# A kernel of graph layers and routed experts: row carried by the expert results, beta added earlier, results loaded eight ahead, last additions on two engines

**Profiler page.** The page is one execution under the profiler, slowest core; times in us unless marked ns, Lnnn a source line. Parts: engine busy times, 40 slices in busy tenths (PEclk is TensorE's granted clock), DMA queues, the critical chain, the costliest instruction groups (busy, mean ns, idle before and its releaser), DMA issues.

```text
span 882.4 us, 16011 instructions
## 1 busy us (share of the span) xinstructions
PE 819.0 (93%) x4642; PEld 676.6 (77%) x4642; DVE 732.8 (83%) x2309; ACT 546.6 (62%) x1096; POOL 501.7 (57%) x506
## 2 busy tenths in 40 slices
PE   6999999999999999999999999959979999995972
PEld 4777887887787787787887888748969999994420
DVE  5789989989989999999998988958847777774797
ACT  5676765776675685685776675534424444444584
POOL 3365338328426535635644733825777777776696
PEclk9999999999999999999999999969989999998997
DMA  9425102201300300300210100122344333321773
GB/s 295 131 72 167 48 4 62 80 1 37 108 1 31 114 1 25 120 1 22 83 42 13 34 5 6 43 54 75 101 113 110 101 108 102 82 71 40 226 215 107
DMA packets 77215, 67.40 MB, mean 76 GB/s; under 512 B 8834, under 2 KB 63022, under 8 KB 77133
## 3 DMA queue, kind: packets, MB, share of 16 engines
q1 hardware_dynamic: 68272, 49.39, 19.9%
q0 software_dynamic: 8704, 16.93, 5.4%
q10 hardware_dynamic: 156, 0.07, 0.0%
HBM read 44.07 MB, written 23.28 MB: 76 GB/s over the span
## 4 chain that ended last, share of the span: by engine, by line
PE 77%; DVE 12%; SPq 4%; DMA 2%; POOL 2%; issue 2%; ACT 1%; POOLq 0%; ACTq 0%; DVEq 0%
PE bank L556 10%; PE bank L558 10%; PE bank L557 10%; PE bank L586 8%; PE bank L583 8%; PE bank L775 4%; PE bank L603 4%; PE bank L739 3%; PE bank L727 2%; PE bank L658 2%; PE bank L645 2%; PE bank L659 2%; DVE norm L1262 2%; SPq L344 2%; PE bank L747 2%
## 5 line engine op out<-in xcount | busy, mean ns | idle before, releaser
L455 POOL TENSOR_TENSOR halves<-h,halves 128x512 fp32r<-128x512 f32 x80 | 103.8, 1297 | 201.9 <-ACT halves L799 201.5
L470 POOL DMA_INDIRECT dispatched<-payload,slots x128 | 130.1, 1016 | 34.2 <-issue 34.2
L851 ACT ACTIVATE r_sb<-bank,bias_rz 128x512 f32<-128x512 f32 x80 | 54.7, 684 | 112.7 <-PE bank L558 112.7
L907 ACT ACTIVATE adj_raw<-bank 128x512 f32<-128x512 f32 x72 | 43.0, 597 | 106.6 <-PE bank L730 103.9
L799 ACT ACTIVATE halves<-bank 128x256 fp32r<-128x256 f32 (+1 forms) x188 | 93.0, 516 | 8.6 <-PE bank L747 8.0
L556 PE MATMUL bank<-halves,w_hh_hi 128*128 128x512 f32 x240 | 95.2, 397 | 1.4 <-POOL halves L455 1.4
L558 PE MATMUL bank<-halves,w_hh_hi 128*128 128x512 f32 x240 | 95.0, 396 | 0.0
L557 PE MATMUL bank<-halves,w_hh_lo 128*128 128x512 f32 x240 | 94.8, 395 | 0.0
L583 PE MATMUL bank<-edges_all,halves 128*128 128x512 f32 x320 | 89.6, 402 | 0.0
L867 ACT ACTIVATE n_sb<-t_sb,cols 128x256 f32<-128x256 f32 x160 | 72.6, 502 | 25.9 <-DVE t_sb L1153 25.3
L586 PE MATMUL bank<-edges_all,halves 128*128 128x512 f32 x320 | 87.0, 394 | 0.8 <-DVE halves L1148 0.8
(11 more groups left out here) (211 smaller groups left out, 2404.3 us busy)
## 6 DMA issues: line engine op xcount, KB each, us to landing
adj_raw<-in_adj SPq DMA_DIRECT2D x16, 1024.0 KB, 5.3
edges_all<-result SPq DMA_DIRECT2D x32, 256.0 KB, 3.3
adj_raw<-dispatched SPq DMA_DIRECT2D x120, 65.0 KB, 1.9
payload<-in_L_ffn_w SPq DMA_DIRECT2D x8, 512.0 KB, 3.9
out_x<-adj_raw SPq DMA_DIRECT2D x16, 256.0 KB, 2.2
dispatched<-payload,slots POOLq DMA_INDIRECT x128
h<-dispatched SPq DMA_DIRECT2D x24, 65.0 KB, 2.0
dispatched<-pad SPq DMA_DIRECT2D x17, 65.0 KB
```

The source lines that it names most:

```text
L455: pool.tensor_tensor(h_lo[s], h[s][:, :], h_hi[s].bitcast(FP32), ALU.subtract).then_inc(h_lo_ready, 1)
L470: pool.indirect_dma_start(out=dispatched[:, :], out_offset=bass.IndirectOffsetOnAxis(ap=slots[s][:, n:n + 1], axis=0), in_=payload[s][:, n ...
```

**Starting point.**

| what | value |
|---|---|
| time, median of 3 runs | 881.69 us (881.24 to 883.71) |
| the profiled execution, own time | 884.42 us |
| span of its trace | 882.4 us |
| mean granted TensorE clock | 0.975 |
| busy: TensorE (PE) / VectorE (DVE) / ScalarE (ACT) / GpSimd (POOL) | 819.0 / 732.8 / 546.6 / 501.7 us |
| share of the chain that ended last: PE / DVE | 77% / 12% |
| end of the last result's transfer to DRAM | about 813.2 us |
| first statistics of the last stage | 820.6 us |

**Reference program.**

```python
def _L0_ffn_ref(x, gate_w, gate_b, w1, b1, w2, b2, gamma, beta):
    gate_logits = x @ gate_w + gate_b
    topk_vals, topk_idx = jax.lax.top_k(gate_logits, K)        # K = 2 of E = 16
    topk_w = jax.nn.softmax(topk_vals, axis=-1)
    h = jax.nn.relu(jnp.einsum('bsh,ehf->bsef', x, w1) + b1)
    expert_out = jnp.einsum('bsef,efh->bseh', h, w2) + b2
    sel = jnp.take_along_axis(expert_out, topk_idx[:, :, :, None], axis=2)
    moe = jnp.sum(topk_w[..., None] * sel, axis=2)
    y = x + moe
    mu = jnp.mean(y, axis=-1, keepdims=True)
    var = jnp.var(y, axis=-1, keepdims=True)
    return (y - mu) / jnp.sqrt(var + EPS) * gamma + beta
x = x + _L0_gnn_ref(_layernorm(x), adj, nodemask, ...)         # 5 rounds of a gated graph layer
x = x + _L0_ffn_ref(_layernorm(x), ...)
```

**Modification.**

- The expert stage doubles the hidden rows (`scale=2.0`) and the second bias, and adds the normalised row to each weighted result; the two results of a row then add up to twice the sum that is normalised, and the epsilon is multiplied by four.
- The last stage has no `xf` any more: neither ScalarE's rows nor TensorE's product for it, and the copies of the second normalisation's factors are gone.
- Beta is added to x in place by VectorE, in every third pair of the expert stage from the 14th on.
- Results are loaded eight batches ahead, into sixteen buffers.
- The last addition of a batch is VectorE's for even batches and GpSimd's for odd ones.

```diff
...
         w2_parts = sb("w2_parts", [P, E * FC, 2, D], FP32R)
 
         x1 = sb("x1", [P, B * C, D])
-        norm2_all = sb("norm2_all", [P, B * C, 2])
         base_e = sb("base_e", [P, E])
 
         adj_raw = [sb(f"adj_raw{s}", [P, C, N]) for s in range(S)]
...
         hid_hi = [halves[:, 1, 2, :], agg_hi[:, :]]
         hid_lo = [halves[:, 1, 3, :], agg_lo[:, :]]
 
-        y0, y1 = ([edges_all[:, (k * 4 + q) * N:(k * 4 + q + 1) * N].bitcast(FP32) for q in range(RING)] for k in range(K))
-        xf = [payload[q][:, :, :, :].rearrange("p c k r -> p (c k r)")[:, i * N:(i + 1) * N] for q in range(2) for i in range(2)]
-        x_beta = [adj_raw[0][:, q, :].rearrange("p (c d) -> p c d", c=C) for q in range(RING)]
+        y_room = [edges_all[:, i * N:(i + 1) * N].bitcast(FP32) for i in range(8)] + [adj_raw[0][:, i, :] for i in range(4)]
+        y_room += [payload[q][:, :, :, :].rearrange("p c k r -> p (c k r)")[:, i * N:(i + 1) * N] for q in range(2) for i in range(2)]
+        Y_RING = len(y_room) // 2
+        y0, y1 = y_room[0::2], y_room[1::2]
         final = [adj_raw[1][:, q, :].rearrange("p (c d) -> p c d", c=C) for q in range(RING)]
         norm3 = [sb(f"norm3{q}", [P, C, 2]) for q in range(RING)]
...
                        8: ["map 0"], 9: ["map 1"], 10: ["map 2", "map 3"], 11: ["map"]}
         LAST_NORM, LAST_COPY, LAST_WEIGHT = 1, {0: 0, 4: 1}, {3: 0, 7: 1}
         LAST_SEND = {2: (0, 0, 4), 4: (0, 4, 8), 7: (1, 0, 4), 9: (1, 4, 8)}
-        assert LATE_MAP < SLOTS
+        ADD_BETA = range(LATE_MAP + 3, LATE_MAP + 3 + 3 * B, 3)
+        assert LATE_MAP < SLOTS and ADD_BETA[-1] < PAIRS
 
         def w_piece(i):
...
 
             out_rows = out.rearrange("b (c p) d -> p (b c) d", p=P)
 
-            def move(b):
-                if b + 3 < B:
-                    q = (b + 3) % RING
-                    if b >= 1:
-                        sp.wait_ge(y_ready, b)
-                    for k, dst in enumerate((y0[q], y1[q])):
-                        sp.dma_start(dst.rearrange("p (c d) -> p c d", c=C), result_rows[k][:, bass.ds((b + 3) * C, C), :]).then_inc(loaded_y[q], 16)
-                if b >= 2:
-                    q = (b - 2) % RING
-                    sp.wait_ge(final_ready, b - 1)
-                    sp.dma_start(out_rows[:, bass.ds((b - 2) * C, C), :], final[q]).then_inc(final_stored[q], 16)
-
-            batches(sp, move)
+            def load_results(b):
+                q = b % Y_RING
+                if b >= Y_RING:
+                    sp.wait_ge(y_ready, b - Y_RING + 1)
+                for k, dst in enumerate((y0[q], y1[q])):
+                    sp.dma_start(dst.rearrange("p (c d) -> p c d", c=C), result_rows[k][:, b * C:(b + 1) * C, :]).then_inc(loaded_y[q], 16)
+
+            def store(b):
+                sp.wait_ge(final_ready[b % 2], b // 2 + 1)
+                sp.dma_start(out_rows[:, b * C:(b + 1) * C, :], final[b % RING]).then_inc(final_stored[b % RING], 16)
+
+            for b in range(Y_RING):
+                load_results(b)
+            for b in range(B):
+                if b + Y_RING < B:
+                    load_results(b + Y_RING)
+                store(b)
             for q in range(RING):
                 sp.wait_ge(final_stored[q], B // RING * 16)
...
                     split_lo(k, False)
                 if first and k == LOADS:
                     pool.wait_ge(loaded_bias, 32)
+                    pool.tensor_scalar(bias_raw[:, F:F + D], bias_raw[:, F:F + D], 2.0, None, ALU.mult).then_inc(bias_doubled, 1)
+                    pool.wait_ge(bias_doubled, 1)
                     pool.tensor_copy(bias_hi[:, :], bias_raw[:, :]).then_inc(bias_split_hi, 1)
                     pool.wait_ge(bias_split_hi, 1)
                     pool.tensor_tensor(bias_raw[:, :], bias_raw[:, :], bias_hi[:, :].bitcast(FP32), ALU.subtract).then_inc(bias_split, 1)
...
             def norms(b):
                 if 0 <= b < B:
                     rstd_of(b, norm3_ready, norm3[b % RING], power3_ready, rstd3_ready)
-                if 0 <= b + 1 < B:
-                    q = (b + 1) % RING
-                    pool.tensor_tensor(x_beta[q], x1[:, bass.ds((b + 1) * C, C), :], beta_sb[:, None, :].to_broadcast([P, C, D]), ALU.add).then_inc(x_beta_ready, 1)
+                if 0 <= b - 2 < B and b % 2:
+                    q = (b - 2) % RING
+                    pool.wait_ge(scaled_ready, b - 1)
+                    pool.wait_ge(x_beta_ready, b - 1)
+                    pool.tensor_tensor(final[q], final[q], x1[:, (b - 2) * C:(b - 1) * C, :], ALU.add).then_inc(final_ready[1], 1)
 
             batches(pool, norms)
...
 
                 if 0 <= b < B:
                     q = b % RING
-                    pe.wait_ge(xf_ready, b + 1)
                     if b >= RING:
                         pe.wait_ge(yn_ready, b + 1 - RING)
-                    pe.matmul(ps_y[q][:, :], lhsT=ident[:, :], rhs=xf[q], start=True, stop=False)
-                    pe.wait_ge(loaded_y[q], (b - q) * (32 // RING) + 32)
-                    pe.matmul(ps_y[q][:, :], lhsT=ident[:, :], rhs=y0[q], start=False, stop=False)
-                    pe.matmul(ps_y[q][:, :], lhsT=ident[:, :], rhs=y1[q], start=False, stop=True).then_inc(y_ready, 1)
+                    pe.wait_ge(loaded_y[b % Y_RING], (b // Y_RING + 1) * 32)
+                    pe.matmul(ps_y[q][:, :], lhsT=ident[:, :], rhs=y0[b % Y_RING], start=True, stop=False)
+                    pe.matmul(ps_y[q][:, :], lhsT=ident[:, :], rhs=y1[b % Y_RING], start=False, stop=True).then_inc(y_ready, 1)
 
             batches(pe, add_up)
...
                     act.wait_ge(up_done, p + 1)
                     if p >= 2:
                         act.wait_ge(hid_t_done, p - 1)
-                    act.activation(hid[q], ps_up[q][:, :].rearrange("p (j f) -> p j f", j=2), ACT.Relu).then_inc(hid_ready, 1)
+                    act.activation(hid[q], ps_up[q][:, :].rearrange("p (j f) -> p j f", j=2), ACT.Relu, scale=2.0).then_inc(hid_ready, 1)
                 if 0 <= p - 1 < PAIRS:
                     r = 1 - q
                     act.wait_ge(hid_t_done, p)
...
 
 
             def norms(b):
-                if 0 <= b + 2 < B:
-                    q = (b + 2) % RING
-                    if b + 2 >= RING:
-                        act.wait_ge(y_ready, b + 3 - RING)
-                    for c in range(C):
-                        i = (b + 2) * C + c
-                        last = act.activation(xf[q][:, c * D:(c + 1) * D], x1[:, bass.ds(i, 1), :], ACT.Identity,
-                                              bias=norm2_all[:, bass.ds(i, 1), 0], scale=norm2_all[:, bass.ds(i, 1), 1])
-                    last.then_inc(xf_ready, 1)
                 if 0 <= b - 1 < B:
                     q = (b - 1) % RING
                     act.wait_ge(rstd3_ready, b)
...
                 i = post_index(g, s)
                 v.wait_ge(payload_ready, i + 1)
                 v.tensor_copy(payload[s][:, :, :, D + 1].bitcast(I32), dest[:, bass.ds(i * C, C), :])
-                v.tensor_copy(norm2_all[:, bass.ds(i * C, C), :], norm2[s][:, :, :])
 
             def post_gate(g, s, part):
...
                     v.wait_ge(down_done, p - 1)
                     down = ps_down[q][:, :].rearrange("p (j i d) -> p j i d", j=2, i=2)
                     for j in range(2):
-                        v.tensor_scalar(res[u][:, j, :], down[:, j, 0, :], slot[u][:, j, D:D + 1], None, ALU.mult).then_inc(res_part, 1)
+                        v.scalar_tensor_tensor(res[u][:, j, :], down[:, j, 0, :], slot[u][:, j, D:D + 1], slot[u][:, j, 0:D], ALU.mult, ALU.add).then_inc(res_part, 1)
                     for j in range(2):
                         v.wait_ge(res_part, (p - 2) * 2 + j + 1)
                         last = v.scalar_tensor_tensor(res[u][:, j, :], down[:, j, 1, :], slot[u][:, j, D:D + 1], res[u][:, j, :], ALU.mult, ALU.add)
                     last.then_inc(res_ready, 1)
+                if p in ADD_BETA:
+                    b = ADD_BETA.index(p)
+                    rows_of = x1[:, b * C:(b + 1) * C, :]
+                    v.tensor_tensor(rows_of, rows_of, beta_sb[:, None, :].to_broadcast([P, C, D]), ALU.add).then_inc(x_beta_ready, 1)
 
             pairs(v, unit)
...
                         last = v.bn_aggr(norm3[q][:, c, :], stat2[:, c, :])
                     last.then_inc(y_aggr, 1)
                 if before:
-                    v.wait_ge(scaled_ready, b - 1)
-                    v.wait_ge(x_beta_ready, b - 1)
-                    v.tensor_tensor(final[r], final[r], x_beta[r], ALU.add).then_inc(final_ready, 1)
+                    if b % 2 == 0:
+                        v.wait_ge(scaled_ready, b - 1)
+                        v.wait_ge(x_beta_ready, b - 1)
+                        v.tensor_tensor(final[r], final[r], x1[:, (b - 2) * C:(b - 1) * C, :], ALU.add).then_inc(final_ready[0], 1)
                 if now:
                     v.wait_ge(y_aggr, b + 1)
```

(10 more changed lines are left out.)

**Estimate beforehand.** VectorE was taken to bound the last stage at 3.6 us a batch. The sum 881.7 - 8.3 (fifteen batches) + 1.0 (last addition) + 0.3 (expert stage), a little less for copies gone, gave 874.5 us, range 870.5 to 878.5.

**Outcome.** Run time went down by 1.1%.

The changed kernel takes 874.19 us, median of 5 runs (871.1 to 875.63), against 883.71 us (881.24 to 884.39) for the kernel before in the same comparison: ratio 0.9894, 95% interval 0.9868 to 0.9921. The profiled execution took 871.1 us.

A forecast was written before the change was run, and what follows sets the result against it.

The forecast's parts named there:

- A wait for GpSimd, read from an operation too small for its time: Last stage: VectorE's 128x4 operation on the moments takes 1.15 us because it waits for GpSimd's x plus beta additions, 1.74 us.
- VectorE is the bound: Last stage of the kernel before: one batch takes 3.6 us, and the chain of waits runs through VectorE alone.
- the round trip from the moments to the next scaling ends last: Last stage after the change: power, small product and ScalarE's rows take about 3.4 us; two batches cost 3.4 + 2.75 = 6.15.
- the 3.05 of the sum: Last stage: predicted us for each batch after the change; fifteen batches save 15 x 0.55 = 8.3 us.
- GpSimd gets every second last addition, about as long as the one removed, and this costs only at the end: Last stage: GpSimd takes every second final addition, leaving VectorE about 2.75 us in even batches, 2.2 in odd; about 1.0 lost.
- The last batch's addition on GpSimd gives back 1.0: End of the last stage: the last batch's final addition, now on GpSimd, costs about 1.0 us of the gain.
- Beta additions in the expert stage hide: Expert stage: sixteen additions of about 0.6 us go to VectorE, busy 15.2 of 20 us, and should hide; perhaps 0.3 lost.
- Loads eight ahead matter little: transfers are not what ends the batches now: Last stage: loading results eight batches ahead matters little, and first results come no earlier; no term in the sum.
- Relief of ScalarE and TensorE: Last stage: the change takes the xf rows off ScalarE and a third of the matmuls off TensorE; no term in the sum.

**Why the prediction was right, and where a step of it failed.**

The forecast was 874.5 us, and 874.2 was measured. The main cause of the gain is that GpSimd's sixteen additions of x plus beta are gone from the last stage. Before, VectorE's 128x4 operation on the moments stood still until GpSimd's 128x512 addition ended; it took 1.15 us of the 3.6 us of each batch, and 0.08 us of the chain afterwards. Leaving out those sixteen additions alone, with all else as before, gave 873.9 us against 883.1. The changed kernel with all last additions on VectorE took 872.6 us, and 881.6 with the sixteen beta additions put back on GpSimd in its last stage.

That the forecast lies within 0.3 us is luck. It was counted from 881.7 us, where the kernel before took 883.7 in the comparison, and its terms come to a gain of 7.2 us, where 9.5 was measured: the two misses cancel. In the two traces the last stage is 8.1 us shorter; where the other 1.4 come from no run shows.

- *A wait for GpSimd, read from an operation too small for its time*: right. In the trace of before the two end within 0.03 us of each other in a settled batch. "VectorE is the bound" was half of it: GpSimd's power needs VectorE's moments, GpSimd's addition follows the power, and VectorE's next moments wait for the addition. 1.39 + 0.20 + 1.81 = 3.40 us on GpSimd and the hand-over back make the 3.6.
- *Then the round trip from the moments to the next scaling ends last, 3.4 + 2.75 = 6.15 us for two batches*: right, 5.95 measured: from the end of the moments to the scaling 838.31 - 835.00 = 3.31 us, and 2.64 us on VectorE. Half of 6.15 is 3.08 and not the 3.05 of the sum, which would have given 7.9 us instead of 8.3 for fifteen batches; measured were 9.3, about 0.62 a batch.
- *GpSimd gets every second last addition, about as long as the one removed, and this costs only at the end*: the cost came at the end alone, but the prediction gave no reason why these additions should not hold VectorE's moments as the removed ones did. In the settled rounds they do not, because they wait for the scaling by gamma: in the round shown GpSimd's addition ends at 840.13 us, and VectorE's small operation comes at 840.79. With all last additions on VectorE the kernel took 872.6 us, and two batches the same 5.95 us.
- *The last batch's addition on GpSimd gives back 1.0*: right in size, 1.1 us more behind the last moments, but only half of it is that addition, 1.26 us instead of 0.69. The other half is the wait that the change removes, come back once: GpSimd's addition for batch 13 holds VectorE's for batch 14, 1.64 us instead of 0.69. The sum did not have it.
- *Beta additions in the expert stage hide*: right as far as it can be seen. VectorE has 1.2 us more work in a stretch of 20, TensorE stays busy all of it, and the last stage began at 810.3 us on average in four traces with and in four without them. A few tenths of a us could not be seen in their scatter of 4 to 5 us.
- *"Loads eight ahead matter little: transfers are not what ends the batches now"*: for the two kernels compared it came out, since 873.9 us was reached with loads three ahead. The reasoning fell short: it judged the new queue, loads and stores in another order, by the waits of the old pace. With only the depth set back to four buffers the changed kernel took 884.8 us: a load then stands in the queue behind a store that waits for the last addition, TensorE waits 18.8 us for results behind the first batch, and the whole gain is gone. With four buffers and the old queue order it took 876.3. So eight ahead brings no gain of its own that is shown, but the changed order, with every second addition on GpSimd, needs more than four.
- *Relief of ScalarE and TensorE*: the sum gave it no term, and none is seen. With xf kept and the beta additions left out, ScalarE's rows set 2.92 us a batch, level with the changed kernel's 2.97.

**What to carry to other kernels.**

When a tiny operation takes a microsecond, look at what the other engine was doing at its end: here the answer was a large addition on GpSimd, and taking it out of that stage accounts for the whole gain within the noise. Where on the round a large addition falls decides: the eight that GpSimd still makes, at another place, hold VectorE up once, at the end. When a queue both loads and stores in program order, count which store each load stands behind and what that store waits for, not only how many buffers there are: four buffers were enough at 2.92 us a batch in the old order with VectorE's additions (873.9 us), and lost the whole gain in the new order with every second addition on GpSimd (884.8 us).

**What the runs showed of the hardware.**

VectorE and GpSimd held each other up for whole operations. GpSimd's 128x512 addition took 1.26 us with only VectorE's statistics and moments beside it, and 1.81 us where VectorE's 128x512 addition (0.58 us) fell beside it. VectorE's 128x4 operation took 0.16 us alone and up to 1.24 us when it came during GpSimd's addition, and a VectorE 128x512 addition that began 0.79 or 0.64 us after GpSimd's took 1.03 or 1.64 us and ended 0.55 us after it. VectorE's four statistics operations, which read TensorE's sums from PSUM, took 0.88 to 0.89 us with or without GpSimd's addition beside them. The small operation was held in either form, by an immediate number or by a second tensor, which was not expected.

The Trainium skill, page "SBUF — State Buffer", section "SBUF: two separate sides", calls the pair of ports that the two engines share an exclusive lock, held for a whole instruction by whichever starts first; it counts VectorE's operations in a two-port mode among those that take it, and those with two SBUF inputs too, against a GpSimd operation that reads SBUF. By that rule the 0.55 us that GpSimd lost and the 1.24 us of VectorE's small operation come from the same lock, and the durations agree. Whether the form with an immediate number ran in a two-port mode no run here shows. That VectorE's addition started first in the settled batch is not shown: the record has it 0.03 us behind GpSimd's (855.10 and 855.07 us).
